# Layer 1's first score group placed between projection tasks, with half-row transfers, and four PSUM banks for layer 0's first queries

**Profiler page.** One profiled execution on the slowest core, in us unless ns is written; L12 is line 12 of the kernel. 1 busy time (PEld: TensorE's weight loads), 2 busy tenths in 40 slices (PEclk: granted clock), 3 DMA queues, 4 the chain that ended last, 5 costly groups with the idle time before them and its releaser, 6 DMA issues. The chain is left out here.

```text
span 1866.5 us, 27310 instructions
## 1 busy us (share of the span) xinstructions
PE 1688.7 (90%) x8938; PEld 1240.7 (66%) x8938; DVE 1078.1 (58%) x2465; ACT 852.1 (46%) x1608; POOL 705.0 (38%) x745
## 2 busy tenths in 40 slices
PE   6889995999968999999999999699669999979998
PEld 5578884888747667666676666477545555448887
DVE  3446668999237677776777766445266677500122
ACT  3545554443216555555555555343115556643331
POOL 1201112444636555665556655383001121224221
PEclk9999997999979999999999999899859999989999
DMA  9820002220100000000000000462602243132111
GB/s 249 285 72 22 22 11 62 68 61 16 46 31 5 17 17 32 17 16 17 16 32 16 17 17 12 153 205 94 155 1 50 53 78 68 39 95 63 40 47 50
DMA packets 107675, 110.48 MB, mean 59 GB/s; under 512 B 38816, under 2 KB 70016, under 8 KB 107552
## 3 DMA queue, kind: packets, MB, share of 16 engines
q1 hardware_dynamic: 103456, 101.58, 19.9%
q10 hardware_dynamic: 4096, 7.34, 1.1%
HBM read 81.34 MB, written 27.39 MB: 58 GB/s over the span
## 5 line engine op out<-in xcount | busy, mean ns | idle before, releaser
L1212 POOL TENSOR_SCALAR a_p<-a_p,a_rinv 128x640 f32<-128x640 f32 (+7 forms) x256 | 190.0, 745 | 175.7 <-DVE a_rinv L1138 174.6
L1169 ACT ACTIVATE a_p<-a_sm,a_nmax 128x640 f32<-128x640 f32 (+7 forms) x256 | 198.6, 776 | 106.1 <-DVE a_nmax L1130 103.3
L1915 DVE CUSTOM_DVE_ANT_0 ga_sm<-ps,strip 128x640 f32<-128x640 f32 (+7 forms) x256 | 186.2, 755 | 104.2 <-PE ps L1829 102.6
L1130 DVE CUSTOM_DVE_ANT_0 a_sm<-ps,maskb 128x640 f32<-128x640 f32 (+7 forms) x256 | 192.7, 753 | 92.9 <-PE ps L1074 89.5
L1935 ACT ACTIVATE ga_pt<-ps 128x1024 f32<-128x1024 f32 (+1 forms) x192 | 148.0, 810 | 108.8 <-PE ps L1852 107.8
L1086 PE MATMUL ps<-ident,a_p 128*128 128x128 f32 x1152 | 173.2, 276 | 12.2 <-DVE a_pt L1145 12.0
L1829 PE MATMUL ps<-ga_kst,ga_qst 96*128 96x512 f32 (+3 forms) x384 | 129.8, 413 | 43.6 <-DVE ga_nmax L1915 26.7
L1974 POOL TENSOR_SCALAR_AFFINE_SELECT ga_pt<-ga_pt 128x512 f32<-128x512 f32 x64 | 40.6, 635 | 316.8 <-ACT ga_pt L1935 316.8
L1086 PEld LDWEIGHTS ps<-ident,a_p 128*128 128x128 f32 x1152 | 133.7, 141 | 35.1 <-DVE a_pt L1145 11.2
L1829 PEld LDWEIGHTS ps<-ga_kst,ga_qst 96*128 96x128 f32 x384 | 72.1, 211 | 123.0 <-DVE ga_nmax L1915 80.9
L1101 PE MATMUL ps<-a_pt,vst 128*64 128x512 f32 (+3 forms) x768 | 150.8, 501 | 1.8 <-DVE a_pt L1145 1.1
(11 more groups left out here) (272 smaller groups left out, 3974.0 us busy)
## 6 DMA issues: line engine op xcount, KB each, us to landing
op_wo<-in_L_attn_o_w SPq DMA_DIRECT2D x16, 512.0 KB, 6.8
ctx_d<-a_ctxst SPq DMA_DIRECT2D x16, 512.0 KB, 3.0
ctxn<-ctx_d SPq DMA_DIRECT2D x32, 256.0 KB, 3.4
ctxn<-wvo_d SPq DMA_DIRECT2D x32, 256.0 KB, 4.1
ga_qst<-qkd SPq DMA_DIRECT2D x48, 128.0 KB, 4.7
f_wr<-in_L_ffn_w SPq DMA_DIRECT2D x20, 256.0 KB, 2.5
op_wq<-in_L_attn_q_b_w SPq DMA_DIRECT2D x16, 288.0 KB, 4.9
x<-in_L_attn_hidden_states SPq DMA_DIRECT2D x16, 256.0 KB, 4.0
```

The costliest lines, as they stand in the source:

```text
L1130: dve.tensor_tensor_reduce(out=sm[kind][:, 0:w], in0=slots[kind][:, 0:w], in1=maskb[:, MASK_OFF[t]:MASK_OFF[t + 1]], scale=-scale, scalar= ...
L1169: act.activation(p[kind][:, v // 2 % 2, 0:w], sm[kind][:, 0:w], ACT.Exp, bias=nmax[:, v % 4:v % 4 + 1], scale=-1.0, accum_out=rsum[:, v % ...
L1212: pool.tensor_scalar(mine, mine, rinv[:, v % 4:v % 4 + 1], 1.0, ALU.mult, ALU.mult).then_inc(norm_done, 1)
L1915: dve.tensor_tensor_reduce(out=sm[kind][:, 0:w], in0=slots[kind][:, 0:w], in1=strip[:, S - w:], scale=-1.0, scalar=3.0e38, op0=ALU.add, op ...
```

**Starting point.**

| what | value |
|---|---|
| time, median of 3 runs | 1865.36 us (1863.81 to 1867.5) |
| the profiled execution: its time, and its span | 1868.59 us, 1866.5 us |
| TensorE busy | 1688.7 us (90%) |
| VectorE busy | 1078.1 us (58%) |
| ScalarE busy | 852.1 us (46%) |
| GpSimd busy | 705.0 us (38%) |
| mean granted TensorE clock | 0.955 |

**Computes.**

```python
# layer 0: queries of 32 heads from a latent, scores, softmax over the selected keys
q_lat = rmsnorm(hidden_states @ q_a_w, q_a_norm_w)
q = (q_lat @ q_b_w).reshape(b, s, H, QKD).transpose(0, 2, 1, 3)
...
# layer 1
q = jnp.dot(x, Wq).reshape(b, t, H, HD).transpose(0, 2, 1, 3)
kv = jnp.dot(x, Wkv).reshape(b, t, G, 2, HD).transpose(2, 3, 0, 1, 4)
...
scores = jnp.where(causal[None, None], -jnp.inf, jnp.einsum('bhqd,bhkd->bhqk', q, k))
weights = jax.nn.softmax(scores * (1.0 / HD ** 0.5), axis=-1)
ctx = jnp.einsum('bhqk,bhkd->bhqd', weights, v)
```

**Modification.** The first pair's four query pieces get a bank each. In layer 1 the projection's tasks are put in another order (all T, then all V), the first group's 32 score products and maxima stand between the products of tasks 7, 8 and 10 to 14, the first group is stored and fetched by halves of the rows, its maxima are transposed behind task 14, and the transfer of its shifts is issued in the projection's block, between the fetches of groups 1 and 2. The buffer of raw weight blocks has two places in place of three, with other load positions.

```diff
+    first_banks = (3, 4, 5, 7)
+    def bank_of(pair, k):
+        return bank_q if pair != FIRST else first_banks[k]
...
-            if n:
+            if pair != FIRST:
                 pe.wait_ge(q_evac, START + n)
...
-def load_group(sp, qkd, qst, kst, q_in, k_in, g):
+def shift_group(sp, qst, nT, first, g):
+    b = g % NB1
+    sp.wait_ge(first["nt_done"], START + g + 1)
+    for h in range(REP1):
+        r0 = KQ1 + h % 2
+        sp.dma_start(f32(qst[r0:r0 + 1, b, h // 2]).rearrange("o (t n) -> o t n", n=P),
+                     nT[h * ST:(h + 1) * ST, g % 2]).then_inc(first["shift_in"][b], 16)
+
+def load_group(sp, qkd, qst, kst, q_in, k_in, g, at=slice(0, S)):
...
-    LOAD_AT = {(0, 4): 0, (0, 6): 1, (0, 8): 2, (1, 0): 3, (1, 2): 4, (1, 4): 5}
-    SPLIT_AT = {(0, 8): 0, (0, 10): 1, (0, 12): 2, (1, 4): 3, (1, 6): 4, (1, 8): 5}
+    LOAD_AT = {(0, 4): 0, (0, 6): 1, (0, 11): 2, (0, 13): 3, (1, 1): 4, (1, 5): 5}
+    SPLIT_AT = {(0, 8): 0, (0, 10): 1, (0, 14): 2, (1, 1): 3, (1, 5): 4, (1, 8): 5}
-    tasks = [("T", m, 0) for m in (NQ, 0, 1, 2, 3)] + [("V", t, 0) for t in range(4)]
-    tasks += [("T", m, 1) for m in (NQ, 0, 1, 2, 3)] + [("V", t, 1) for t in range(4, ST)]
+    tasks = [("T", m, 0) for m in (NQ, 0, 1, 2, 3)] + [("T", m, 1) for m in (NQ, 0, 1, 2, 3)]
+    tasks += [("V", t, 0) for t in range(ST)]
+    SMALL, BIG = (7, 8), (10, 11, 12, 13, 14)
+    LAST = 14
+    units = [(h, t) for t in range(4) for h in range(REP1)] + [(h, t) for t in range(4, ST) for h in range(REP1)]
+    places = {}
+    for v in range(UNITS1 // 2):
+        places.setdefault((SMALL[v // 8], v % 8 // 2), []).append(v)
+    for v in range(UNITS1 // 2):
+        n, k = divmod(v * 5 // 4, DT)
+        places.setdefault((BIG[n], k), []).append(UNITS1 // 2 + v)
+        slots = [ps[:, 4 + 2 * k:6 + 2 * k, :].rearrange("p b n -> p (b n)") for k in range(2)]
...
-                    if (m, h) == (0, 1):
-                        sp.wait_ge(zero_a, START + 2)
-                        sp.wait_ge(zero_b, START + 3)
-                        sp.wait_ge(stored[NQ], START + 64)
-                        sp.wait_ge(stored[0], START + 64)
-                        load_group(sp, qkd, qst, kst, q_in, k_in, 0)
-                    if (m, h) == (1, 1):
-                        load_group(sp, qkd, qst, kst, q_in, k_in, 1)
+                    if m == 0:
+                        if h == 0:
+                            sp.wait_ge(zero_a, START + 2)
+                            sp.wait_ge(zero_b, START + 3)
+                        sp.wait_ge(stored[NQ], START + 32 * (h + 1))
+                        sp.wait_ge(stored[0], START + 32 * (h + 1))
+                        load_group(sp, qkd, qst, kst, q_in, k_in, 0, at)
+                load_group(sp, qkd, qst, kst, q_in, k_in, 1)
+                shift_group(sp, qst, nT, first, 0)
                 sp.wait_ge(stored[1], START + 64)
                 load_group(sp, qkd, qst, kst, q_in, k_in, 2)
...
+                    if n == LAST + 1:
+                        act.wait_ge(first["turned"], START + 1)
+                        act.copy(nT[:, 0], ps[0:UNITS1, 7, 0:P]).then_inc(first["nt_done"], 1)
...
+                def maximum(v):
+                    h, t = units[v]
+                    wide = (t + 1) * P
+                    dve.wait_ge(first["scored"], START + v + 1)
+                    if v >= 2:
+                        dve.wait_ge(first["max_done"], START + v - 1)
+                    dve.tensor_tensor_reduce(out=ctxn[:, v % 2, 0:wide], in0=slots[v % 2][:, 0:wide], in1=strip[:, S - wide:],
+                                             scale=-1.0, scalar=3.0e38, op0=ALU.add, op1=ALU.min,
+                                             accum_out=nmax[:, 0, h * ST + t:h * ST + t + 1]).then_inc(first["max_done"], 1)
...
-                for n in lows[4:]:
-                    low(n)
+                for n in range(4, LAST + 1):
+                    for k in range(DT):
+                        for v in places.get((n, k), ()):
+                            maximum(v)
+                    if n in lows:
+                        low(n)
...
+                def score(v):
+                    h, t = units[v]
+                    if v in (0, UNITS1 // 2):
+                        pe.wait_ge(q_in[0], START + 96 * (v // (UNITS1 // 2) + 1))
+                        pe.wait_ge(k_in[0], START + 96 * (v // (UNITS1 // 2) + 1))
+                    if v >= 2:
+                        pe.wait_ge(first["max_done"], START + v - 1)
+                    wide = (t + 1) * P
+                    for k0 in range(0, wide, HALF):
+                        k1 = min(k0 + HALF, wide)
+                        ins = pe.matmul(slots[v % 2][:, k0:k1], qst[0:KQ1, 0, h // 2, t * P:(t + 1) * P],
+                                        kst[0:KQ1, 0, h % 2, k0:k1], start=True, stop=True)
+                    ins.then_inc(first["scored"], 1)
...
+                        for v in places.get((n, k), ()):
+                            score(v)
...
+                    if n == LAST:
+                        pe.wait_ge(first["max_done"], START + UNITS1)
+                        pe.transpose(ps[0:UNITS1, 7, 0:P], nmax[:, 0], ident[:, :]).then_inc(first["turned"], 1)
...
-                for v in range(UNITS):
-                    score(0, v)
-                turn(0)
...
-                for g in range(G1):
+                for g in range(1, G1):
                     for v in range(UNITS):
                         maximum(g, v)
...
-                take_shift(0)
```

More of the change, by code:

```diff
@@ L1243, in latent_queries @@
     W_STEP = 12
+    FIRST = 0
     bank_q = 7
+    first_banks = (3, 4, 5, 7)
     q = {"ident": ident}
+    def bank_of(pair, k):
+        return bank_q if pair != FIRST else first_banks[k]
     def make(c, sems):
@@ L1275, in pe_piece @@
             for h in range(2):
-                ins = mm3(pe, ps[:, bank_q, :], (wh[:, h, a], wl[:, h, a]), (qlh[:, h, at], qll[:, h, at]),
+                ins = mm3(pe, ps[:, bank_of(pair, k), :], (wh[:, h, a], wl[:, h, a]), (qlh[:, h, at], qll[:, h, at]),
                           h == 0, h == 1)
@@ L1287, in dve_piece @@
             at = slice(g * HALF, (g + 1) * HALF)
-            dve.tensor_tensor(t2[64:96, g], ps[96:P, bank_q, :], sinT[96:P, at], ALU.mult)
-            dve.tensor_tensor(t2[96:P, g], ps[64:96, bank_q, :], sinT[64:96, at], ALU.mult)
-            dve.tensor_tensor(t1[:, g], ps[:, bank_q, :], cosT[:, at], ALU.mult).then_inc(q_evac, 1)
+            bank = bank_of(pair, k)
+            dve.tensor_tensor(t2[64:96, g], ps[96:P, bank, :], sinT[96:P, at], ALU.mult)
+            dve.tensor_tensor(t2[96:P, g], ps[64:96, bank, :], sinT[64:96, at], ALU.mult)
+            dve.tensor_tensor(t1[:, g], ps[:, bank, :], cosT[:, at], ALU.mult).then_inc(q_evac, 1)
         def pool_add(pool, pair, k):
@@ L1391, with loaded @@
 KQ1 = 2 * KR1
-def load_group(sp, qkd, qst, kst, q_in, k_in, g):
+UNITS1 = REP1 * ST
+def loaded(g):
+    return 16 * 6 * (g // NB1 + (2 if g % NB1 == 0 else 1))
+def shift_group(sp, qst, nT, first, g):
[6 more added lines that the diff above has]
+def load_group(sp, qkd, qst, kst, q_in, k_in, g, at=slice(0, S)):
     b = g % NB1
@@ L1401, in load_group @@
             r0 = KR1 * a + r * HD1
-            sp.dma_start(f32(kst[r0:r0 + HD1, b, a]), k_v[g][l]).then_inc(k_in[b], 16)
+            sp.dma_start(f32(kst[r0:r0 + HD1, b, a, at]), k_v[g][l][:, at]).then_inc(k_in[b], 16)
         for r, l in enumerate((0, 1, 0)):
             r0 = KR1 * a + r * HD1
-            sp.dma_start(f32(qst[r0:r0 + HD1, b]), q_v[g][a][l]).then_inc(q_in[b], 16)
+            sp.dma_start(f32(qst[r0:r0 + HD1, b, :, at]), q_v[g][a][l][:, :, at]).then_inc(q_in[b], 16)
 def outputs_to_queries(nc, c, ps, ident, x, ctx_d, wvo_d, xnh, xnl, wq, wkv, qkd, v32, ctxn, raw, sums, qst, kst, q_in,
-                       k_in):
+                       k_in, strip, nmax, nT, first):
     NS = 4
@@ L1418, in outputs_to_queries @@
     BLOCKS = [NQ] + list(range(NQ)) + [NQ + 1]
-    LOAD_AT = {(0, 4): 0, (0, 6): 1, (0, 8): 2, (1, 0): 3, (1, 2): 4, (1, 4): 5}
-    SPLIT_AT = {(0, 8): 0, (0, 10): 1, (0, 12): 2, (1, 4): 3, (1, 6): 4, (1, 8): 5}
+    LOAD_AT = {(0, 4): 0, (0, 6): 1, (0, 11): 2, (0, 13): 3, (1, 1): 4, (1, 5): 5}
+    SPLIT_AT = {(0, 8): 0, (0, 10): 1, (0, 14): 2, (1, 1): 3, (1, 5): 4, (1, 8): 5}
     ROOT_AT, TURN_AT, HIGH_AT, LOW_AT = 6, 8, 9, 10
-    LANDED = [16 * DT, 16, 16, 16 * DT + 16, 32, 16 * DT + 16]
-    tasks = [("T", m, 0) for m in (NQ, 0, 1, 2, 3)] + [("V", t, 0) for t in range(4)]
-    tasks += [("T", m, 1) for m in (NQ, 0, 1, 2, 3)] + [("V", t, 1) for t in range(4, ST)]
+    LANDED = [16 * DT, 16, 16 * DT + 16, 32, 16 * DT + 32, 16 * DT + 32]
+    tasks = [("T", m, 0) for m in (NQ, 0, 1, 2, 3)] + [("T", m, 1) for m in (NQ, 0, 1, 2, 3)]
[9 more added lines that the diff above has]
+        places.setdefault((BIG[n], k), []).append(UNITS1 // 2 + v)
     TURNED = 4
@@ L1428, in outputs_to_queries @@
```

(56 more changed lines are left out.)

**Estimate beforehand.** The prediction took layer 0's first score as set by the VectorE, GpSimd and ScalarE chain, and layer 1's five stretched V tasks as VectorE-bound. It summed 6 + 23 = 29 us off 1865, about 1836 us, range 1827 to 1848.

**Effect.** Faster: a run takes 1.7% less time than it did.

The changed kernel took 1833.42 us (median of four runs, 1830.01 to 1838.06) against 1866.43 us before (four runs, 1863.81 to 1868.26): a ratio of 0.9826, 95% interval 0.9800 to 0.9852. The forecast was 1836 us, between 1827 and 1848.

What follows compares the result with a forecast made beforehand.

Steps and rivals of the forecast that it cites:

- Layer 0, a bank for each of the first four query pieces: 6 of 7 us expected: Layer 0, first head pair: query pieces run back to back without waiting for VectorE between them, saving 6 of 7 us.
- The chain over VectorE, ScalarE and GpSimd: Layer 0, first head pair: with four banks this chain, about 3 us a piece, sets the first score.
- The sixteen large maxima would stretch five of the projection's V tasks to about 16 us, the small ones would hide: Layer 1 projection: five V tasks, products some 7 us, stretch to about 16, VectorE-bound; the small sixteen maxima hide mostly.
- The term that failed: 22 to 24 us in layer 1, with a first keys product at 1364 to 1366: Layer 1, grouped attention: first keys product near 1364 to 1366 instead of 1387.80, some 22 to 24 us earlier.
- The turn of the block, from SyncE's last issue to TensorE's first product: Layer 1, between projection and grouped attention: the same 3.3 us turnover as before, with TensorE restarting near 1360.
- The four scores ahead of the keys: Layer 1, after TensorE restarts near 1360: four scores of group 1 put the first keys product near 1364 to 1366.
- The term that was missing: "what follows is unchanged": Layer 1, everything behind the first keys product: claimed unchanged, with no gain or loss in the sum.
- the 29 of the forecast: Whole kernel: 6 us from layer 0 plus 23 us from layer 1, taken off 1865 us.
- The rival that would have made it slower: Layer 1 projection: late halved fetches stall TensorE, clock falls to 0.50, 27 us of products take 54; about 1868 us; slower 0.04.

**Why the prediction was right in its mechanism, and which of its terms were off.**

The main cause of the 33 us (1866.43 to 1833.42) is in layer 1. The first group's 32 score products and row maxima stood alone in their own block, behind an idle wait for the block's start; now they run between the projection's products, on operands that come in two halves. From the last row statistics to the first keys product the trace needs 63.66 us in place of 91.74. With everything else kept and the scores put behind the last projection task, the kernel took 1851.78 us, 18.4 more, 14.4 of them on that way; with the first group fetched in whole rows it took 1849.11, 15.7 more, and its profile shows one wait of TensorE for the fetch of 14.16 us.

*What the interleaving does not explain.* Even with the scores behind the tasks, the way to the first keys product is 78.09 us, 13.7 shorter than before. By the traces it splits into three parts, which no run took apart. TensorE's idle 14.63 us between the projection and the first score are gone, since the first group is there when the last task ends. The scores with their maxima take 27.8 us, not the 35.2 from 1347.82 to 1382.99: both PSUM slots now have two banks and large scores follow large ones, which may be the reason; the clock is 0.50 in both. And 8.5 us are lost at the end: 13.3 from the transposed maxima to the first keys product where there were 4.8, because group 2's fetch and the turn of the block now stand behind the shifts.

*Layer 0, a bank for each of the first four query pieces: 6 of 7 us expected.* The first score starts 16.01 us behind the block's start, not 22.66: 6.65 us. The chain over VectorE, ScalarE and GpSimd sets it, as forecast; TensorE waits 3.94 us for GpSimd's low part of the second piece. With the one bank put back the way is 22.64 us, and the total 1839.02 us, 5.6 more. From the first score to layer 1's statistics the changed kernel's profile takes 1.77 us longer than before; its clock is 0.76 from 1167 to 1174, where the kernel before has 1.00 at the like place. The profiles of the four other kernels take 737.8 to 739.5 us for this way, like the kernel before (738.86), so the 1.77 us are not put down to the change.

*The sixteen large maxima would stretch five of the projection's V tasks to about 16 us, the small ones would hide.* The sixteen large maxima take 15.5 us on VectorE (1324.53 to 1340.07), without gaps worth a name. The halves landed in time for both parts: from 1311 to 1341 TensorE was busy 27.62 of 30 us, at a clock of 0.98.

*The term that failed: 22 to 24 us in layer 1, with a first keys product at 1364 to 1366.* It came at 1356.19, and the layer 1 part gave 28.08 us. Of the 8 to 10 us between, 3.5 are the lead with which layer 1's statistics came (1292.53, not 1296.06), which the forecast counted apart; the rest sits in the way from the transposed maxima on. The turn of the block, from SyncE's last issue to TensorE's first product, was priced at 3.3 us, taken from the trace before (1344.52 to 1347.82); it measured 1.2 (1352.07 to 1353.27). The four scores ahead of the keys measured 2.9 us (1353.27 to 1356.19), not 4 to 6. The 3.3 us were not all the turn: behind its last issue SyncE waited 1.9 us for a store to land, in the waits of the kernel before from 1330 to 1350 (us in total, times, longest):

```profile
SPq L1495 <- DMA qkd<-oq_ol: 1.9, 1, 1.9
```

The changed kernel's waits from 1330 to 1356 have no such line.

*The term that was missing: "what follows is unchanged".* In the changed kernel's profile the part from the first keys product to the end takes 2.59 us less. Nearly all of it is there at the first output copy of the grouped attention, 19.22 us behind the first keys product in place of 21.74. TensorE's instructions are the same; its clock is 0.50 until about 1404 before, 16 us behind the first keys product, and until about 1367 after, 11 us behind it. The Trainium skill's page "TensorE: Matmul & The Clock Gate", section "Part 1: The HAM clock gate", states two clock levels, half and full, and none between. These traces agree: before, the clock is 0.50 from 1387.8 to 1403 and 1.00 from 1405 to 1406, so the values between are mixtures of the two in time. The 2.59 us do not hold in every profile: with the one bank put back and layer 1 as in the changed kernel, the first output copy comes early too (19.55 us), but a later stretch at a clock of 0.53 takes 4.3 us, and the whole part is 478.61 us, as before the change (478.70).

*What was luck.* By the spans, layer 0 gave 6.65 us against 6 and layer 1 gave 28.08 against 23, together 5.7 us more than the 29 of the forecast. The parts that the forecast did not have (1.35 and 1.77 us lost, 2.59 gained) nearly cancel, and the whole times fell by 33.0 us where the two spans differ by 34.2. So the total came out 3 us from the forecast (1833.42 against 1836), nearer than its layer 1 term did.

*The rival that would have made it slower* was TensorE stalling in its tasks on late halves, at about 1868 us. It did not happen here, but it is no straw man: fetching whole rows brings that wait, and half of the gain goes. Its price does not add up from its own terms: 27 us of products that take 54 put 27 us on 1836, which makes 1863, and no figure was given for the stall itself.

*What is left on the table, and what it is worth.* The next block waits for SyncE, which issues group 2's fetch behind the shifts. With that fetch issued first, the first keys product came 5.3 us earlier behind the row statistics: 4.0 us by the order, and 1.3 because TensorE's clock held longer behind the transposed maxima, as it did with the one bank put back. The total was 1832.40 us, not to be told from 1833.42: in the profiled execution a stretch of 11 us at a clock of 0.54 in the grouped attention took 4.3 us back, a stretch that the run with one bank has too. The page "Trainium Kernel Development and Optimization" of the Trainium skill, section "Key Constraints", says that issuing transfers from several engines saves only the sequencer's issue time. Here the block waits for just that time, 5.5 us for twelve transfers; no run moved an issue to another engine. A second piece is the copy of the shifts: ScalarE first takes the result of the task behind the transposition, so the copy comes 3.1 us behind it. In the run with all scores behind the last task, where the copy waits for no further task, it comes 0.4 us behind. No run moved the copy alone.

**What to carry to other kernels.**

When a stage begins with work for one engine and the stage before ends with work for another, look for pieces of the first whose operands are ready early, and count what makes them ready: here interleaving the maxima and fetching by halves each lost about half of the gain when taken away alone. Price what stands between the last useful result and the next block (transfers that one queue still has to issue, the turn of the block) from the trace, piece by piece; a gap taken as a whole from one place need not recur in another, as 1.9 of the 3.3 us here were a wait for a store. And read a gain at its own place as well as in the total, beside a run that leaves that place alone: 5.3 us were plain between two landmarks and invisible in the total, and 1.3 of them were the clock's.

**What the runs showed of the hardware that was not expected.**

Half-clock stretches of TensorE turn up in code that was not changed, and not in every kernel's profile. In the grouped attention, with the one bank put back and with group 2's fetch first, one begins some 76 us behind the first keys product (a clock of 0.53 from 1434 to 1445, 0.54 from 1426 to 1437) and costs 4.3 us between the same two output copies. With whole rows it is shorter at the like place (0.65 from 1448 to 1452) and costs 1.4 us; with the scores behind the last task it comes earlier (0.55 from 1407 to 1426). Neither the kernel before nor the changed kernel has it, although the run with one bank has the changed kernel's layer 1. A shorter one, at 0.76 from 1167 to 1174, stands in the changed kernel alone. What brings them is left open. Differences of two or three tenths of a per cent in this kernel (4.3 of 1833 us are 0.23%) are therefore within what the clock alone can give or take.
